# Sixteen experts for every token, or two: rows sorted by expert through DRAM

**Trace summary.** How to read it: one execution, slowest core, us unless ns; L and a number is a source line. 1 busy time by engine, 2 the same in 40 slices (tenths; PEclk the granted TensorE clock), 3 DMA queues, 4 the chain that set the end, 5 groups by cost and what they waited for, 6 DMA issues and landing times.

```text
span 521.3 us, 8001 instructions
## 1 busy us (share of the span) xinstructions
PE 480.8 (92%) x2384; PEld 286.8 (55%) x2384; DVE 325.3 (62%) x574; ACT 230.9 (44%) x355; POOL 207.5 (40%) x152
## 2 busy tenths in 40 slices
PE   6574977889999999999999999999999999999995
PEld 4331646645666666655555555555555555555553
DVE  1768483755444468577786766656566666666664
ACT  1296653644555554533345433334333433343431
POOL 1006575557633332345334332333232433243423
PEclk9798795699999999999999999999999999999999
DMA  2391002002222220653444343333433334333310
GB/s 60 73 179 28 1 1 61 0 2 44 75 75 73 73 74 31 154 141 90 93 108 113 82 106 85 97 79 98 92 103 97 96 82 97 83 92 92 93 49 9
DMA packets 51393, 40.16 MB, mean 77 GB/s; under 512 B 30991, under 2 KB 50347, under 8 KB 51371
## 3 DMA queue, kind: packets, MB, share of 16 engines
q1 hardware_dynamic: 50791, 39.81, 32.5%
q10 hardware_dynamic: 580, 0.07, 0.1%
HBM read 30.31 MB, written 3.42 MB: 65 GB/s over the span
## 4 chain that ended last, share of the span: by engine, by line
PE 78%; POOL 6%; DVE 5%; ACT 4%; SPq 3%; DMA 2%; issue 1%; POOLq 0%; DVEq 0%
PE ps L925 20%; PE ps L935 18%; PE ps L926 16%; PE ps L810 7%; PE ps L821 6%; PE ps L943 2%; POOL band_a L404 2%; ACT th L509 2%; SPq L225 2%; PE ps L762 1%; POOL ln_sq L394 1%; POOL ln_c L391 1%; POOL ln_s L409 1%; SPq L227 1%; DMA xk<-in_x 1%
## 5 line engine op out<-in xcount | busy, mean ns | idle before, releaser
L642 ACT ACTIVATE sil<-ps 128x496 f32<-128x496 f32 x192 | 112.2, 585 | 180.7 <-PE ps L926 180.6
L1295 DVE TENSOR_TENSOR prod<-sil,ps 128x496 f32<-128x496 f32 x192 | 128.6, 671 | 96.9 <-ACT sil L642 91.5
L455 POOL TENSOR_TENSOR acc<-acc,res 128x496 f32<-128x496 f32 x72 | 92.4, 1284 | 168.8 <-DVE res L1305 168.8
L925 PE MATMUL ps<-x,w_hi 128*128 (+1 forms) x384 | 158.5, 413 | 1.0 <-DVE prod L1295 1.0
L926 PE MATMUL ps<-x,w_lo 128*128 (+1 forms) x384 | 148.8, 388 | 0.0
L925 PEld LDWEIGHTS ps<-x,w_hi 128*128 128x128 f32 x384 | 72.1, 188 | 76.9 <-DVE prod L1295 59.3
L935 PE MATMUL ps<-prod,w_s 128*64 128x496 f32 x384 | 101.0, 605 | 0.4 <-DVE prod L1295 0.4
L926 PEld LDWEIGHTS ps<-x,w_lo 128*128 128x128 f32 x384 | 72.3, 188 | 10.6
L580 ACT ACTIVATE att<-ps 108x744 f32<-108x744 f32 (+1 forms) x56 | 43.4, 790 | 49.1 <-PE ps L810 49.1
L1305 DVE TENSOR_TENSOR res<-ps,db 128x496 f32<-128x496 f32 x84 | 56.0, 667 | 1.4 <-PE ps L935 1.4
L821 PE MATMUL ps<-att,xs 108*64 108x372 f32 (+1 forms) x224 | 46.1, 499 | 0.9 <-DVE o_t L1141 0.5
(11 more groups left out here) (136 smaller groups left out, 455.1 us busy)
## 6 DMA issues: line engine op xcount, KB each, us to landing
db<-dt_d SPq DMA_DIRECT2D x96, 248.0 KB, 4.1
xs<-xn_all SPq DMA_DIRECT2D x16, 189.0 KB
x<-x_s SPq DMA_DIRECT2D x8, 371.0 KB, 3.0
w_f<-in_L_ffn_w SPq DMA_DIRECT2D x4, 512.0 KB
h_c<-h_d SPq DMA_DIRECT2D x12, 124.0 KB
xk<-in_x SPq DMA_DIRECT2D x8, 174.0 KB
out<-fin SPq DMA_DIRECT2D x11, 124.0 KB
h_d<-h_s SPq DMA_DIRECT2D x8, 162.0 KB
```

The costliest lines, as they stand in the source:

```text
L455: nc.gpsimd.tensor_tensor(acc[:], acc[:], res[p % 2][:], ALU.add).then_inc(add_done, 1)
L642: nc.scalar.activation(sil[e % 2][:], ps[:, e % 2, 0:CH], ACT.Silu).then_inc(sil_done, 1)
L925: nc.tensor.matmul(ps[:, 2 * j + k, 0:CH], w_hi[j][:, e, :], xc, start=True, stop=False)
L1295: tt(prod[e % 4][:], sil[e % 2][:], ps[:, 2 + e % 2, 0:CH], ALU.mult).then_inc(prod_done, 1)
```

**Old kernel.**

- median of 3 runs: 525.24 us (523.29 to 528.24)
- profiled execution, own time: 523.15 us
- its span: 521.3 us
- mean granted TensorE clock: 0.962
- TensorE matmul busy: 480.8 us (92%)
- VectorE busy: 325.3 us (62%)
- ScalarE busy: 230.9 us (44%)
- GpSimd busy: 207.5 us (40%)
- DMA: 51,393 packets, 40.16 MB

**Task.**

```python
def _L0_attn_ref(input, q_weight):
    query = jnp.einsum('bnd,de->bne', input, q_weight)
    att = jax.nn.sigmoid(jnp.einsum('bnd,bmd->bnm', query, input))
    return jnp.einsum('bnm,bmd->bnd', att, input)

def _L0_ffn_ref(x, gate_w, gate_b, w1, w2, w3):
    logits = jnp.einsum('bsd,de->bse', x, gate_w) + gate_b
    probs = jax.nn.softmax(logits, axis=-1)
    top_probs, top_idx = jax.lax.top_k(probs, 2)
    top_probs = top_probs / jnp.sum(top_probs, axis=-1, keepdims=True)
    dispatch = jnp.sum(jax.nn.one_hot(top_idx, n_experts, dtype=x.dtype) * top_probs[..., None], axis=-2)
    h1 = jnp.einsum('bsd,edh->bseh', x, w1)
    h2 = jnp.einsum('bsd,edh->bseh', x, w2)
    hidden = jax.nn.silu(h1) * h2
    expert_out = jnp.einsum('bseh,eho->bseo', hidden, w3)
    return jnp.einsum('bseo,bse->bso', expert_out, dispatch)

h = _L0_tok_ref(x, ...)
h = h + _L0_attn_ref(_layernorm(h), q_weight)
h = h + _L0_ffn_ref(_layernorm(h), gate_w, gate_b, w1, w2, w3)
```

**Patch.** Routing becomes a part of every attention step, for one batch, and also counts the rows of each expert with two small matmuls against a triangle and a block of ones. Each row (64 values, its number, its first slot, two weights) is written to DRAM twice by GpSimd, to its slot in the region of each of its two experts. After the last batch a table of 108 blocks (first row, expert) is made on chip; the engines read it into registers. The expert stage then takes groups of four blocks of 128 rows: load, transpose, split, hidden products, SiLU, product, transpose, projection, weighting, and a scatter of the result rows to DRAM, to the place of the token in one of two arrays. At the end both arrays and the residual are loaded, added and stored. The window bands move from GpSimd to VectorE, as do centring and norming of the second layer norm; the loops of the attention stage are unrolled.

```diff
-CH, NCH = 496, 12
-TOKP = CH * NCH
+BLK, GRP = 128, 4
+NBLK = (2 * TOK + E * (BLK - 1)) // BLK
+NG = NBLK // GRP
...
+XR = C + 4
+CAP, YCAP = TOK + BLK, TOK + (E + SPARE) * BLK
+LOADS, STORES = 3, 4
+PP, PJ = 112, TOK // 112
+PARTS = (0, 14, 27, 40, 53)
+EACH = 10
...
     @block.sync
+        sp.wait_ge(total_ready, 1)
+        for e in range(E):
+            end = sp.value_load(total_i[0:1, e:e + 1], min_val=e * CAP, max_val=e * CAP + TOK)
+            sp.dma_start(x_d[bass.ds(end, BLK), :], pad[:, e, :]).then_inc(pads_stored, 16)
...
+        sp.wait_ge(table_ready, 1)
+        sp.wait_ge(x_scattered, NB * NT * 2 * 16)
+        sp.wait_ge(pads_stored, (E + 1) * 16)
+        for g in range(NG):
+            if g >= LOADS:
+                sp.wait_ge(xg_ps, g - LOADS + 1)
+                sp.wait_ge(share_ready, g - LOADS + 1)
+            for j in range(GRP):
+                i = g * GRP + j
+                at_row = sp.value_load(first_i[0:1, i:i + 1], min_val=0, max_val=E * CAP + (SPARE - 1) * BLK)
+                rows = x_d[bass.ds(at_row, BLK), :]
+                sp.dma_start(xin[g % LOADS][:, j, C:C + XR], rows).then_inc(xb_loaded[g % LOADS], 16)
+                sp.dma_start(xin[g % LOADS][:, j, 0:C], rows[:, 0:C]).then_inc(xb_loaded[g % LOADS], 16)
+        for k in range(STORES):
+            sp.wait_ge(y_stored[k], len(range(k, NG, STORES)) * GRP * 16)
+        for n, (lo, hi) in enumerate(zip(PARTS, PARTS[1:])):
+            for k, y in enumerate((y1, y2)):
+                rows = y_d[k * YCAP:k * YCAP + TOK, :].rearrange("(p j) c -> p j c", j=PJ)
+                sp.dma_start(y[:, lo:hi, :], rows[:, lo:hi, :]).then_inc(y_loaded[n], 16)
...
     @block.gpsimd
+        def scatter_x(n):
+            b, k, t = n // (2 * NT), n // NT % 2, n % NT
+            if n % (2 * NT) == 0:
+                pool.wait_ge(rw_ready, b + 1)
+                pool.wait_ge(slots_ready, b + 1)
+            rows = tile_n(t)
+            nc.gpsimd.indirect_dma_start(x_d, bass.IndirectOffsetOnAxis(ap=slot_i[0:rows, b, k, t:t + 1], axis=0),
+                                         xrow[0:rows, b, t, :], None).then_inc(x_scattered, 16)
+        for b in range(1, NB):
+            if b >= 3:
+                for n in range((b - 3) * EACH, (b - 2) * EACH):
+                    scatter_x(n)
+            rstd_b(b)
+        for n in range((NB - 3) * EACH, NB * NT * 2):
+            scatter_x(n)
+        for g in range(NG):
+            pool.wait_ge(y_ready, g + 1)
+            for j in range(GRP):
+                nc.gpsimd.indirect_dma_start(
+                    y_d, bass.IndirectOffsetOnAxis(ap=goes_to[g % STORES][:, j:j + 1], axis=0),
+                    yb[g % STORES][:, j, :], None).then_inc(y_stored[g % STORES], 16)
...
     @block.tensor
+        def expert_of(i):
+            return pe.value_load(expert_i[0:1, i:i + 1], min_val=0, max_val=E - 1)
+        def hidden(g):
+            pe.wait_ge(xlo_sb, g + 1)
+            if g >= 2:
+                pe.wait_ge(prod_done, g - 1)
+            for j in range(GRP):
+                e = expert_of(g * GRP + j)
+                into = ps[:, 2 + 2 * (g % 2) + j // 2, (j % 2) * 2 * HID:(j % 2 + 1) * 2 * HID]
+                x_j = xg[g % 2][:, j * BLK:(j + 1) * BLK]
+                for w in (w_hi, w_lo):
+                    cols = w[:].rearrange("d e k h -> d (e k h)")[:, bass.ds(e * (2 * HID), 2 * HID)]
+                    last = nc.tensor.matmul(into, x_j, cols, start=w is w_hi, stop=w is w_lo)
+            last.then_inc(h_ready, 1)
+        def project(g):
+            pe.wait_ge(pt_sb, g + 1)
+            if g >= 2:
+                pe.wait_ge(y_ready, g - 1)
+            for j in range(GRP):
+                e = expert_of(g * GRP + j)
+                last = nc.tensor.matmul(ps[:, (7, 1)[g % 2], j * C:(j + 1) * C], prod_t[g % 2][:, j * BLK:(j + 1) * BLK],
+                                        w3_s[:].rearrange("h e o -> h (e o)")[:, bass.ds(e * C, C)], start=True, stop=True)
+            last.then_inc(out_done, 1)
+        for g in range(NG + 2):
+            if g < NG:
+                hidden(g)
+            if g + 1 < NG:
+                x_in(g + 1)
+            if 0 <= g - 1 < NG:
+                prod_in(g - 1)
+            if g >= 2:
+                project(g - 2)
...
     @block.vector
+        def step(b):
+            par, tail, late = b % 2, 0 <= b - 1 < NB, 0 <= b - 3 < NB
             if tail:
                 attended(b - 1)
+            if late:
+                for part in range(0, 6):
+                    route(b - 3, part)
+            if tail:
+                residual(b - 1)
+            if late:
+                for part in range(6, 11):
+                    route(b - 3, part)
+                choose(b - 3)
+            if b + 1 < NB:
                 key_lo(b + 1, 1 - par)
+            if tail:
+                variance(b - 1)
+            if late:
+                place_rows(b - 3)
+            if b + 1 < NB:
                 query_lo(b + 1, 1 - par)
+            if tail:
+                normed(b - 1)
+            if 0 <= b - 2 < NB:
+                logits(b - 2)
...
+        for b in range(1, NB + 3):
+            step(b)
```

More of the change, by code:

```diff
@@ L85, in build @@
     neg_half = at("neg_half", [TW, 2 * NT])
+    ltri = at("ltri", [TW, TW])
+    ones = at("ones", [TW, 128])
+    count_i = at("count_i", [128, E + MOST + NB * NT + 1 + E + SPARE], mybir.dt.uint32)
+    count_f = at("count_f", [128, E + MOST + NB * NT + 1 + E + SPARE])
+    cap_row, steps_row = count_f[:, 0:E], count_f[:, E:E + MOST]
+    ids = count_f[:, E + MOST:E + MOST + NB * NT].rearrange("q (b t) -> q b t", t=NT)
+    row = count_f[:, E + MOST + NB * NT:E + MOST + NB * NT + 1]
+    pad_ids = count_f[:, E + MOST + NB * NT + 1:]
+    before = at("before", [128, E + 1, E])
+    inside = at("inside", [TW, 1])
     w_off = place[0]
     w_f = [at(f"w{k}_f", [128, E * HID]) for k in (1, 2)]
[L88 to L89 removed]
+    w_hi = at("w_hi", [128, E, 2, HID], F32R)
+    w_lo = at("w_lo", [128, E, 2, HID], F32R)
     w3_s = at("w3_s", [HID, E, C])
     h_all = at("h_all", [TW, NB, NT, C])
+    n_off = place[0]
     xn_all = at("xn_all", [TW, NB, NT, C])
+    k_off = place[0]
     xk = at("xk", [KW, NPAIR, NT, 2, C])
@@ new lines, in build @@
+    slot = at("slot", [TW, 2, NT])
+    slot_i = at("slot_i", [TW, NB, 2, NT], mybir.dt.uint32)
+    att = [at(f"att{p}", [TW, 2, NQ]) for p in range(2)]
+    total = at("total", [128, E])
+    pad = at("pad", [128, E + SPARE, XR])
+    held = at("held", [128, E])
+    total_i = at("total_i", [1, E], mybir.dt.int32)
+    over = at("over", [128, E, MOST])
+    blocks = at("blocks", [128, E])
+    starts = at("starts", [128, E + 1])
+    starts_m = at("starts_m", [128, E + 1, E])
+    past = at("past", [128, E])
@@ new lines, in build @@
+    jump = at("jump", [128, E])
+    found = at("found", [128, 4])
+    wide = at("wide", [128, 2, 128])
+    first_slot = at("first_slot", [128, NBLK])
+    first_i = at("first_i", [1, NBLK], mybir.dt.int32)
+    expert_i = at("expert_i", [1, NBLK], mybir.dt.int32)
+    assert place[0] <= 229376
+    place[0] = a_base
+    xin = [at(f"xin{k}", [BLK, GRP, C + XR]) for k in range(LOADS)]
+    xg = [at(f"xg{k}", [128, GRP * BLK], F32R) for k in range(2)]
+    sil = [at(f"sil{k}", [BLK, GRP, HID]) for k in range(2)]
@@ new lines, in build @@
+    prod = [at(f"prod{k}", [BLK, GRP, HID]) for k in range(2)]
+    prod_t = [at(f"prod_t{k}", [HID, GRP * BLK]) for k in range(2)]
+    yb = [at(f"yb{k}", [BLK, GRP, C]) for k in range(STORES)]
+    share = at("share", [BLK, 4, GRP])
+    share_w = [at(f"share_w{k}", [BLK, GRP]) for k in range(2)]
+    goes_to = [at(f"goes_to{k}", [BLK, GRP], mybir.dt.uint32) for k in range(STORES)]
+    assert place[0] <= a_end
+    y1 = at("y1", [PP, PJ, C], offset=w_off)
+    y2 = at("y2", [PP, PJ, C], offset=n_off)
@@ L204, in build @@
[L204 to L209, removed]
+    centred, sq2, var2, rstd2, xn2_ready, x2t_ps, x2_ready = (
+        sem(n) for n in ("centred", "sq2", "var2", "rstd2", "xn2_ready", "x2t_ps", "x2_ready"))
@@ L252, in store_h2 @@
             sp.wait_ge(h2_ready, b + 1)
[L253 to L268, removed]
+            rows = h2_d[b * NW:b * NW + (NT - 1) * TW, :].rearrange("(t p) c -> p t c", p=TW)
+            sp.dma_start(rows, h_all[:, b, 0:NT - 1, :]).then_inc(h2_stored, 16)
+            sp.dma_start(h2_d[b * NW + (NT - 1) * TW:(b + 1) * NW, :], h_all[0:TL, b, NT - 1, :]).then_inc(h2_stored, 16)
         sp.wait_ge(sums_read, 1)
@@ L281, in _ @@
[L281 to L293, removed]
@@ L296, in load_db @@
[L296 to L304, removed]
@@ L306, in chunk @@
[L306 to L338, removed]
@@ L628, in _ @@
         bands_out(NPAIR - 1)
-        step(0, 0, True, False, False)
-        step(1, 1, True, True, False)
-        with act.Fori(0, 2) as i:
-            step(i * 2 + 2, 0, True, True, True)
-            step(i * 2 + 3, 1, True, True, True)
-        step(6, 0, True, True, True)
```

(258 more changed lines are left out.)

613 lines of the change are left out of this document (260 added, 353 removed).

**Forecast.** TensorE bounds both stages before the change and stops being the bound by itself; GpSimd's scatters and small packets are the new price. 213 + 81 + 10 + 154 + 25 gives 483, rounded to 485 us, range 440 to 565.

**After the run.** The kernel now needs 10.5% more time.

The changed kernel takes 580.24 us (median of 4 runs, 578.75 to 581.83) against 524.26 us (523.1 to 528.24): a ratio of 1.105, 95% interval 1.099 to 1.112. It is slower by about 56 us. The profiled execution took 580.29 us, its span is 578.5 us, and the mean granted TensorE clock fell from 0.962 to 0.69.

What follows compares the result with a forecast made beforehand.

Steps and rivals of the forecast that it cites:

- start of the scatters that stand behind attention: End of attention, put at 213 us, where the expert stage started before the change; from there 62 scatters follow.
- 62 scatters of rows: GpSimd after attention: 62 of the 112 scatters of rows follow its end, 81 us that nothing hides.
- landing, first load, first split: Between the last scatter of rows and the expert groups: 10 us for table and first load.
- 27 groups: Expert stage: 27 groups of four blocks at 5.7 us each, 154 us.
- end: Behind the last group: 25 us for the last landings, two result loads, addition and store, with four landings of 4.1 us.
- The price of a scatter: GpSimd's indirect scatter of 128 rows: 1.3 us, geometric mean of a 0.43 us packet bound and a 4.1 us load landing.
- a scatter of 2 us: Slower case on GpSimd: 2 us a scatter instead of 1.3 gives about 590 us; slower by over 1% had chance 0.27.
- The stall that goes is paid back by 25 more small VectorE operations a batch: Attention: the roughly 14 us wait for VectorE's routing of four batches goes, the added operations cost it back; 213 us stays.
- TensorE is close behind with its waits; I take 5.7 us: Expert stage, per group: scatters 5.2 us, packets 5.1 us, TensorE close behind with its waits; 5.7 us taken.
- under 5.6 us: TensorE's matmuls for four blocks: eight products of 256 columns and twelve smaller, at 0.28 to 0.41 us each as upper bound.
- sevenfold: Expert stage: TensorE's part shrinks about sevenfold, with 108 blocks of 128 rows instead of 16 x 5,936 rows.
- packets on the DMA queues: Expert stage: 41,472 small packets take 138 us, or 5.1 us a group.

**Why the prediction was wrong.**

The prediction was 485 us, faster; measured were 580 us, slower. The expert stage became 112 us shorter, but 169 us came up around it: attention 32 us longer, 101 us between the stages, in which TensorE stands nearly idle while GpSimd issues the scatters of rows one after another, and 36 us behind the last group. And the stage shrank less than forecast, because register reads of TensorE and SyncE stretch a group of four blocks to 7.2 us. The wait for the scatters and the register reads are the main cause. With half of the scatters of rows, in a kernel that leaves out the second expert of each token, the time was 536.5 us; with the reads replaced by constants (and TensorE kept busy in the wait, which by itself gave nothing) 520.8 us; and with both 485.1 us, a ratio of 0.920 to the kernel before. That the last number equals the forecast is chance: it belongs to half of the scatters.

The wait behind attention was in the forecast, at 81 us; what the forecast missed stands mainly in two other terms. Term by term, in us, by the marks in the trace of the changed kernel:

| term | forecast | measured | difference |
|---|---|---|---|
| start of the scatters that stand behind attention | 213 | 248.6 | 36 |
| 62 scatters of rows | 81 | 86.8 | 6 |
| landing, first load, first split | 10 | 14.0 | 4 |
| 27 groups | 154 | 193.4 | 39 |
| end | 25 | 35.8 | 11 |
| sum | 483 | 578.5 | 96 |

- The price of a scatter, for which no row of the kernel before stood, was put at 1.3 us between two bounds. That held: 1.4 us on average for the 62 scatters of rows, 1.26 us for the results. The one way to a slower time that the prediction named, a scatter of 2 us and about 590 us, did not happen; that the time came out near that number is chance.
- "The stall that goes is paid back by 25 more small VectorE operations a batch" was the first step that failed. It paid the stall back and more: a step of attention went from 14.2 us to 16.5 to 16.8 us; by the chain of waits, the routing stands in VectorE's queue ahead of operands that TensorE needs for the next batch. Attention was also some 8 us later from its third step on (the same transposes at 139.3 us instead of 130.9), for a reason that stays open. Together its last matmul ended 21 us later (235.3 us instead of 214.1). And the 62 scatters do not start at the end of attention's matmuls but behind the last batch's reciprocal root, which itself follows ten earlier scatters in the same queue of GpSimd, at 248.6 us: 13 us more. With the 1 us by which 213 us had been set too early, that step cost 36 us.
- "TensorE is close behind with its waits; I take 5.7 us" was the second. The sum priced the matmuls ("under 5.6 us" a group, though its own upper bounds, eight at 0.41 us and twelve at 0.28 us, make 6.6 us) and not the reading of table entries into registers, which each engine does for itself, in order, before the instruction that needs the entry. Hidden products with a read started 0.88 us apart whether the granted clock was full or half; at that price TensorE's eight reads a group would be 7.0 of the 7.2 us, an estimate. Without TensorE's reads the time fell by 17 us and SyncE's reads became the limit (1.57 us a block with the read, 0.95 us without); without both, GpSimd's result scatters set the pace and the stage, from first group to last scatter, took 154 us instead of 212.
- The half clock, which the changed kernel shows from 245 us on, suggests a third explanation. It does not fit the trace: in the changed kernel groups at a granted clock of 0.50 took 7.25 us on average and groups at 0.76 to 0.77 took 7.26 us. Filling the wait with small matmuls up to the very first group kept the clock full until then, but it fell to half with the second block, and the time stayed at 580.8 us. What a clock of 1.0 all through the stage would give beside the reads was not measured.
- The end was 11 us longer than estimated, because GpSimd was still issuing result scatters until 558 us, 16 us after TensorE's 27th pass over its groups. Then 2.2 us of landing, two result arrays, the addition and the store followed one another with nothing beside them; these took 20 us, less than the 25 us estimated.

The rest of the reasoning held: TensorE's work shrank (though not sevenfold: its matmuls were busy for 302 us in the expert stage before and for 165 us after), the 62 late scatters had nothing to hide behind, and packets on the DMA queues never set the pace (a DMA share of 0.24 in the stage, some 47 us of its 196, where 138 us had been forecast). One limit was found that the prediction did not see: with half of the scatters of rows, 16 padding stores on SyncE, each with a register read, took 17.4 us and held the first load back, so that halving the scatters brought the expert stage forward by 42 us and not by 50 to 55. That the attention steps would return to 14.2 us with routing taken out was not tried.

**What to carry to other kernels.**

When work becomes sparse through indices made on chip, price the path of the indices too: each scatter as an instruction of one engine's queue, each register read as an instruction of every engine that uses the entry, and the wait from the last index to the first load, in which nothing else can run. Fewer matmuls are worth only what is left after the longest of these serial queues; here what came with the sparse path cost 169 us against a gain of 112 us. And cost a removed wait together with what is put in its place: an operation small in time still delays everything behind it in an in-order queue.

**What the runs showed of the hardware.**

- An indirect scatter occupied GpSimd for 0.98 us with 108 rows of 272 bytes and for 0.96 us with 128 rows of 256 bytes, so between these two no price per row shows; 0.30 us pass to the next one, some take 1.5 us, and the data lands 2.2 to 2.3 us after the issue in the median. The Trainium skill, page "DMA: Bandwidth & Descriptors", section "Anatomy of one DMA — SWDGE (gpsimd) path", gives a fixed cost of about 2.0 us per DMA, most of it the receipt of the write, and calls the making of descriptors small. The landing here agrees; but landings overlap, and what set the pace was the 1.3 us per scatter on GpSimd.
- A register read from the table cost SyncE 0.62 us per block (1.57 against 0.95 us). On TensorE hidden products with a read stood 0.88 us apart at both clock levels; without it they stood 0.42 us apart at half clock and 0.24 us at full. The same page, section "Latency and other measured facts", names a floor of about 600 ns for `tensor_load`; if that is the register read here, SyncE's number agrees.
- With TensorE kept busy by small matmuls up to the first rows, its granted clock went from 1.0 (2.4 GHz) to 0.50 (1.2 GHz) with the second block of the stage, after the engine had stood still for about 2.5 us ahead of the first block and 0.4 us ahead of the second.
